# A four-layer graph network on one core: another written order of tiles, x loaded by slabs, some tiles of layer 1 multiplied whole

**Profile.** How to read it: one execution, slowest core, us unless ns; L and a number is a source line. 1 busy time by engine, 2 the same in 40 slices (tenths; PEclk the granted TensorE clock), 3 DMA queues, 4 the chain that set the end, 5 groups by cost and what they waited for, 6 DMA issues and landing times.

```text
span 936.2 us, 10864 instructions
## 1 busy us (share of the span) xinstructions
PE 826.5 (88%) x3680; PEld 675.4 (72%) x3680; DVE 692.5 (74%) x1263; ACT 619.6 (66%) x1033; POOL 162.1 (17%) x176
## 2 busy tenths in 40 slices
PE   0399999989874999898799999979699999999998
PEld 0277788877653887676578888858488888788886
DVE  5775867779887866888886566579955655699996
ACT  4778976647996755878766645477644544577774
POOL 3212212111232100203221111043300200000000
PEclk9989999999995999989999999999899999999999
DMA  9999998767471465677676555569356555599990
GB/s 376 421 422 422 420 403 307 265 227 273 175 280 69 156 235 194 270 279 266 264 270 225 181 224 207 198 226 381 125 212 224 192 208 193 203 379 379 387 373 23
DMA packets 34760, 246.54 MB, mean 263 GB/s; under 512 B 3856, under 2 KB 3984, under 8 KB 5136
## 3 DMA queue, kind: packets, MB, share of 16 engines
q1 hardware_dynamic: 33552, 243.74, 68.5%
q10 hardware_dynamic: 1152, 2.10, 0.6%
HBM read 243.73 MB, written 2.10 MB: 263 GB/s over the span
## 4 chain that ended last, share of the span: by engine, by line
PE 67%; DVE 16%; ACT 7%; issue 4%; POOL 3%; DMA 3%; SPq 0%; ACTq 0%; POOLq 0%; DVEq 0%
PE acc L1092 20%; PE acc L1095 20%; PE acc L1094 20%; DVE lo L772 7%; PE m_ps L1074 4%; ACT hi L622 2%; DVE stats L776 2%; DMA raw<-adj_tiles 2%; ACT h L645 1%; PE o_ps L1074 1%; DVE relu_o L796 1%; ACT staged L735 1%; POOL raw L1208 1%; DMA bias<-biases 1%; ACT raw L629 1%
## 5 line engine op out<-in xcount | busy, mean ns | idle before, releaser
L772 DVE TENSOR_TENSOR lo<-raw,hi 128x1024 fp32r<-128x1024 f32 x404 | 486.9, 1230 | 168.8 <-ACT hi L622 162.2
L622 ACT CAST hi<-raw 128x1024 fp32r<-128x1024 f32 x404 | 416.8, 1050 | 237.3 <-PE acc L1095 231.8
L1092 PE MATMUL acc<-hi,s_hi 128*128 128x512 f32 x1024 | 413.2, 404 | 49.7 <-DVE lo L772 34.5
L1094 PE MATMUL acc<-lo,s_hi 128*128 128x512 f32 x1024 | 405.2, 396 | 0.0
L1095 PE MATMUL acc<-hi,s_lo 128*128 128x512 f32 x1024 | 405.1, 396 | 0.0
L1092 PEld LDWEIGHTS acc<-hi,s_hi 128*128 128x128 f32 x1024 | 196.6, 192 | 101.0 <-DVE lo L772 45.8
L1095 PEld LDWEIGHTS acc<-hi,s_lo 128*128 128x128 f32 x1024 | 196.0, 191 | 42.4
L1094 PEld LDWEIGHTS acc<-lo,s_hi 128*128 128x128 f32 x1024 | 196.9, 192 | 39.9
L1208 POOL TENSOR_TENSOR raw<-raw,ident 128x128 f32<-128x128 f32 x64 | 50.3, 815 | 175.4 <-DMA raw<-adj_tiles 98.6
L645 ACT ACTIVATE h<-x,ln_bias,ln_scale 128x128 f32<-128x128 f32 x128 | 52.7, 483 | 38.7 <-POOL ln_bias L1189 37.1
L1187 POOL TENSOR_TENSOR ln_scale<-var_eps,minus_half 128x4 f32<-128x4 f32 x24 | 34.5, 1437 | 188.6 <-DVE minus_mean L786 188.6
(11 more groups left out here) (130 smaller groups left out, 511.3 us busy)
## 6 DMA issues: line engine op xcount, KB each, us to landing
raw<-adj_tiles SPq DMA_DIRECT2D x202, 1024.0 KB, 4.9
raw<-adj_rows SPq DMA_DIRECT2D x28, 1024.0 KB, 10.6
x<-x_rows SPq DMA_DIRECT2D x1, 2048.0 KB, 7.6
out_rows<-x ACTq DMA_DIRECT2D x8, 256.0 KB, 4.4
w<-weights SPq DMA_DIRECT2D x1, 256.0 KB, 7.7
bias<-biases SPq DMA_DIRECT2D x1, 192.0 KB, 8.1
```

Source lines behind the costliest of these rows:

```text
L622: nc.scalar.copy(hi[:, u % SPLIT, :], raw[:, SLOT[n], hh * UNIT:(hh + 1) * UNIT]).then_inc(hi_ready, 1)
L772: nc.vector.tensor_tensor(lo[:, u % SPLIT, :], src, hi[:, u % SPLIT, :].bitcast(FP32), ALU.subtract).then_inc(lo_ready, 1)
L1092: nc.tensor.matmul(acc[bank][:], s_hi[layer % 2][:, j, :], a, start=run not in started, stop=False)
L1094: nc.tensor.matmul(acc[bank][:], s_hi[layer % 2][:, j, :], b, start=False, stop=False)
```

**Timings so far.**

| What | Value |
|---|---|
| Time, median of 3 runs | 938.36 us (936.8 to 938.96) |
| Profiled execution: own time / span | 937.99 us / 936.2 us |
| PE busy | 826.5 us (88%), 3680 matmuls |
| DVE / ACT / POOL busy | 692.5 (74%) / 619.6 (66%) / 162.1 (17%) |
| DMA | 246.54 MB, mean 263 GB/s |
| Mean granted TensorE clock | 0.968 |

**Reference program.**

```python
h = relu(layernorm(x)); x = x + L0(h)   # and so on for L1, L2, L3
L0: A = adj + I;  D = 1/sqrt(sum(A, axis=1));  relu((A * D[:,None] * D[None,:]) @ (h @ W) + b)
L1: h -> mobius_matvec, mobius_add, logmap0 (norms, logs, tanh by row);  adj @ that;  expmap0, relu, ...
L2: the same normalized A as in L0;  (A_norm @ h) @ W.T + b
L3: relu(adj @ (h @ W))
```

**Patch.** Four things change. The order of tiles is written out as a list, and so is the order of the first loads. The list has 236 tiles, 20 of them with two jobs (before: 202 tiles, 54 with two jobs). Thirteen of the tiles that serve layer 1 alone (`WHOLE`) are not split: PE multiplies the raw float32 tile by the unsplit `stage` in one float32 matmul per 128 rows. `x` is loaded slab by slab among the other loads instead of whole at the start. Four tiles (`BY_ADDING`) are row-summed on DVE instead of PE, the row sums have three buffers instead of one, and eleven row pieces instead of five are summed on DVE. `plan` picks the open step with the longest remaining chain, in place of a fixed class and the order of loading.

```diff
+BY_ADDING = {(4, 2), (5, 1), (7, 1), (7, 4)}
+SPLIT_ORDER = """
+    10:0p 30:0p 00:0p 20:0p 21:0p 11:0p 31:0p 40:0p 41:0p 50:0p 51:0p 22:0p 32:0p 42:0p 52:0p 60:0e 33:0p 61:0e 62:0e 43:0p
...
+    57:0e 67:0e 56:0e 47:0e 36:0e 12:0e 13:0e 37:0e 27:0e 24:0e 26:0e 23:0e 25:0e 15:0e 16:0e 17:0e 14:0e 07:0e1p 17:1p
+    02:0e 04:0e1p 06:0e1p 05:0e1p 14:1p 15:1p 03:0e1p 24:1p 16:1p 27:1p 01:0e 13:1p 25:1p 02:1p 12:1p 23:1p 36:1p 35:1p
+    34:1p 67:1p 37:1p 26:1p 01:1e 47:1p 46:1p 11:1e 00:1e 10:1e 21:1e 32:1e 57:1p 45:1p 22:1e 33:1e 56:1p 20:1e 40:1e2p
...
+"""
+FIRST_ORDER = """
+    0.0 0.1 0.2 00 0.3 10 0.4 0.5 0.6 1.0 1.1 1.2 1.3 21 1.4 30 11 1.5 2.0 20 2.1 31 2.2 2.3 22 40 2.4 41 3.0 50 51 33 32
...
+"""
+WHOLE_AT = {(1, 1), (1, 2), (1, 4), (1, 5), (2, 0), (2, 2), (2, 3), (2, 4), (3, 4), (4, 1), (4, 2), (4, 4), (7, 0)}
+WHOLE = {g for g, (i, c, jobs, _) in enumerate(TILE_ORDER) if [layer for layer, _ in jobs] == [1] and (i, c) in WHOLE_AT}
...
-BY_VECTOR = {(i, k) for i, n in ((0, 2), (1, 2), (2, 1)) for k in range(1, 3 * n, 3)}
+BY_VECTOR = {(0, 1), (0, 2), (0, 3), (0, 5), (0, 6), (1, 2), (1, 4), (2, 1), (3, 1), (4, 0), (4, 2)}
...
+def with_x(loads):
+
+    out = [("x", 0)]
+    for n in loads:
+        if n[0] == "piece" and n[2] == 0:
+            out.append(("x", n[1] + 1))
+        out.append(n)
+    return out
...
-JOB, SUMS, LOAD, LANDS_AFTER, FIRST_ISSUE, HANDOVER = 1.36, 0.91, 2.5, 2.1, 7.5, 0.06
+JOB, WHOLE_JOB, SUMS, LOAD, LANDS_AFTER, FIRST_ISSUE, HANDOVER, POW = 1.36, 1.82, 0.91, 2.5, 2.1, 2.6, 0.06, {1: 1.3, 2: 1.7, 3: 2.3, 4: 2.9}
...
-            name = min((n for n in names if waiting[n][1] <= at), key=lambda n: (urgency_of(n), waiting[n][1]))
+            name = min((n for n in names if waiting[n][1] <= at), key=lambda n: (-rest[n], waiting[n][1]))
...
-        row_part = hT
+        row_part = [hT, *o_sb]
...
-            sp.dma_start(x[:], x_in).then_inc(consts_landed, 16)
+            sp.dma_start(rows(x, 0), rows(x_in, 0)).then_inc(x_landed[0], 16)
...
+            def add_rows(i, own, this):
+                total = row_part[i % SUM_BANKS]
...
+                for t in range(2 if first else 0, TILES - 1):
+                    link(row_step, nc.vector.tensor_tensor(total[:], total[:], own[:, t * SLAB:(t + 1) * SLAB], ALU.add))
+                return nc.vector.tensor_tensor(total[:], total[:], own[:, (TILES - 1) * SLAB:], ALU.add)
...
+                if g in WHOLE:
+                    pe.wait_ge(landed[SLOT["tile", g]], 16 * lap(("tile", g)))
+                else:
+                    pe.wait_ge(lo_ready, NO[u] + 1)
...
+                        if g in WHOLE:
+                            at = (hh * 2 + t) * SLAB
+                            last = nc.tensor.matmul(acc[bank][:], stage(c, hh * 2 + t), raw[:, SLOT["tile", g], at:at + SLAB],
+                                                    start=run not in started, stop=g == RUNS[run][-1] and hh == 1 and t == 1)
```

More of the change, by code:

```diff
@@ L34 @@
 SERIES = [1.0 / 11, 1.0 / 9, 1.0 / 7, 1.0 / 5, 1.0 / 3]
[L40 to L67, removed]
+SUM_BANKS = 3
@@ L70, in tile_order @@
+"""
+FIRST_ORDER = """
+    0.0 0.1 0.2 00 0.3 10 0.4 0.5 0.6 1.0 1.1 1.2 1.3 21 1.4 30 11 1.5 2.0 20 2.1 31 2.2 2.3 22 40 2.4 41 3.0 50 51 33 32
+    3.1 42 3.2 3.3 52 60 61 44 4.0 70 62 4.1 43 63 71 4.2 53 5.0 55 65 72 54 73 5.1 66 74 64 6.0 77 76 75
+"""
 def tile_order():
     tiles = []
[L74 to L131, removed]
@@ L132, in tile_order, with first_loads @@
-    return tiles
+    for word in SPLIT_ORDER.split():
+        at, jobs = word.split(":")
+        i, c = int(at[0]), int(at[1])
+        jobs = tuple((int(a), "part" if b == "p" else "end") for a, b in zip(jobs[::2], jobs[1::2]))
+        tiles.append((i, c, jobs, c < i and jobs[0][0] == 0))
+    return tiles
+def first_loads():
+    return [("piece", int(word[0]), int(word[2])) if "." in word else ("tile", int(word[0]), int(word[1]))
+            for word in FIRST_ORDER.split()]
 TILE_ORDER = tile_order()
@@ L141, in tile_at @@
     return next(g for g, t in enumerate(TILE_ORDER) if t[:2] == (i, c) and layer in [j for j, _ in t[2]])
-SUMMED = [[g for g, t in enumerate(TILE_ORDER) if t[0] == i and t[3]] for i in range(SLABS)]
+SUMMED = [[g for g, t in enumerate(TILE_ORDER) if t[0] == i and t[3] and t[:2] not in BY_ADDING] for i in range(SLABS)]
+ADDED = [[g for g, t in enumerate(TILE_ORDER) if t[0] == i and t[3] and t[:2] in BY_ADDING] for i in range(SLABS)]
+ADDING = {g for tiles in ADDED for g in tiles}
+WHOLE_AT = {(1, 1), (1, 2), (1, 4), (1, 5), (2, 0), (2, 2), (2, 3), (2, 4), (3, 4), (4, 1), (4, 2), (4, 4), (7, 0)}
+WHOLE = {g for g, (i, c, jobs, _) in enumerate(TILE_ORDER) if [layer for layer, _ in jobs] == [1] and (i, c) in WHOLE_AT}
+HALVES = [u for u in range(UNITS) if u // 2 not in WHOLE]
+NO = {u: n for n, u in enumerate(HALVES)}
 def piece_segments(i):
@@ L224 @@
           tanh=1.5, stats=1.5, ln=1.8, h=1.7, send=0.1, turn=1.2, x=1.9, s_hi=0.65, s_lo=0.7)
-JOB, SUMS, LOAD, LANDS_AFTER, FIRST_ISSUE, HANDOVER = 1.36, 0.91, 2.5, 2.1, 7.5, 0.06
-IN_LINE = {"piece", "stats0", "ln0", "rows", "row_sum", "deg", "deg1", "dpow", "sum", "turn", "relu", "postpow", "post", "tanh", "x",
+JOB, WHOLE_JOB, SUMS, LOAD, LANDS_AFTER, FIRST_ISSUE, HANDOVER, POW = 1.36, 1.82, 0.91, 2.5, 2.1, 2.6, 0.06, {1: 1.3, 2: 1.7, 3: 2.3, 4: 2.9}
+IN_LINE = {"piece", "add_rows", "stats0", "ln0", "rows", "row_sum", "deg", "deg1", "dpow", "sum", "turn", "relu", "postpow", "post", "tanh", "x",
            "stats", "ln", "h", "turn_h", "hT", "times_w", "m", "dot", "send"}
@@ L245, in plan, with step @@
     previous = {}
-    def step(engine, urgency, name, *after, us=None):
+    def step(engine, name, *after, us=None):
         kind = (engine, name[0])
@@ L252, in step @@
             previous[kind] = name
[L253 to L256, removed]
+        total[name] = (engine, US[name[0]] if us is None else us, after)
+        waiting[name] = [set(after), 0.0]
+        for a in after:
             follows.setdefault(a, []).append(name)
-        if not left:
-            open_steps[engine].append(name)
     follows = {}
@@ L264, in end @@
         ended[name] = at
-        for other in follows.pop(name, []):
+        for other in follows.get(name, []):
             left, ready = waiting[other]
@@ L273, in plan @@
     for i in range(SLABS):
-        step("DVE", 0, ("stats0", i), "consts")
-        step("POOL", 0, ("ln0", i), ("stats0", i))
-        step("ACT", 0, ("h0", i), ("ln0", i), *([("s_lo", 0, i - 2)] if i >= 2 else []))
+        step("DVE", ("stats0", i), "consts", ("landed", ("x", i)))
+        step("POOL", ("ln0", i), ("stats0", i))
+        step("ACT", ("h0", i), ("ln0", i), *([("s_lo", 0, i - 2)] if i >= 2 else []))
         for k in range(len(PIECES[i])):
@@ L280, in plan @@
             if (i, k) in BY_VECTOR:
-                step("DVE", (1, LOADS.index(load)), load, ("landed", load), us=sum(0.15 + (b - a) / 965 for _, _, a, b in runs))
+                step("DVE", load, ("landed", load), us=sum(0.15 + (b - a) / 965 for _, _, a, b in runs))
             else:
-                step("ACT", (1, LOADS.index(load)), load, ("landed", load), us=sum(0.2 + (b - a) / 1130 for _, _, a, b in runs))
+                step("ACT", load, ("landed", load), us=sum(0.2 + (b - a) / 1130 for _, _, a, b in runs))
@@ L284, in plan @@
         own = ("tile", tile_at(i, i, 0))
[L285 to L291, removed]
@@ L292, in plan @@
-        step("DVE", 0, ("s_lo", 0, i), ("s_hi", 0, i), us=1.2)
+        free_again = [("deg", i - SUM_BANKS)] if i >= SUM_BANKS else []
+        for g in ADDED[i]:
+            step("DVE", ("add_rows", g), ("landed", ("tile", g)), *free_again, us=2.1 if g == ADDED[i][0] else 2.8)
+        step("DVE", ("rows", i), ("landed", own), *free_again, *[("add_rows", g) for g in ADDED[i]], us=2.8 if ADDED[i] else 2.1)
+        step("DVE", ("row_sum", i), ("rows", i), *[("piece", i, k) for k in range(len(PIECES[i]))],
+             *[("unit", 2 * g + 1) for g in SUMMED[i]])
@@ L293, in plan @@
+        step("PE", ("deg", i), ("row_sum", i), *([("deg1", i - 1)] if i else []))
+        step("DVE", ("deg1", i), ("deg", i))
+        step("POOL", ("dpow", i), ("deg1", i))
+        step("ACT", ("s_hi", 0, i), ("dpow", i), ("h0", i), us=1.3)
+        step("DVE", ("s_lo", 0, i), ("s_hi", 0, i), us=1.2)
     for g, (i, c, jobs, sums) in enumerate(TILE_ORDER):
         load = ("tile", g)
-        at = (1, LOADS.index(load))
         eye = i == c and jobs[0][0] in (0, 2)
         if eye:
-            step("POOL", 0, ("eye", g), ("rows", i) if jobs[0][0] == 0 else ("landed", load))
+            step("POOL", ("eye", g), ("rows", i) if jobs[0][0] == 0 else ("landed", load))
@@ L299, in plan @@
         for u in (2 * g, 2 * g + 1):
[L300 to L303, removed]
+            after = [("unit", u - 1)] if u else []
+            if g in WHOLE:
+                after.append(("landed", load))
+            else:
+                n = NO[u]
```

(169 more changed lines are left out.)

31 lines of the change are left out of this document (17 added, 14 removed).

**Effect.** Faster: a run takes 4.6% less time than it did.

The changed kernel takes 895.72 us (median of 4 runs, 888.96 to 896.54) against 937.93 us before: a ratio of 0.9543, with a 95% interval of 0.9496 to 0.959. The profiled execution took 888.96 us, with a span of 887.2 us. It is the fastest of the four; the others took 895.6 to 896.5 us at a mean granted clock of 0.990 to 0.992, where this one had 0.996. So some 7 us of the difference between the two profiles come from that one execution.

What follows compares the result with a forecast made beforehand. The prediction took PE to bound the kernel, busy for 826 of 936 us. Its terms were 938 + 5 (PE work) - 5 (start) - 35 (waits) - 8 (low clock), about 895 us, with a range of 870 to 930.

Steps and rivals of the forecast that it cites:

- PE bounds the kernel and its idle time is what can shrink: Whole kernel: PE is busy for 826 of 936 us, and most of its 110 idle us stand in five waits.
- PE work grows by 5 us: Products and row sums on PE: 26 whole units add about 12 us, 32 matmuls fewer take away about 7.
- x by slabs takes 4 to 5 us off the start: Kernel start: some 1.8 of 2.1 MB no longer load before the first pieces, saving 4 to 5 us at 376 GB/s.
- The 70 us of waits behind the start halve: PE waits after the start: new order fills the turn between layers 0 and 1, whole tiles relieve DVE; minus 35 us.
- Steadier work returns 8 us of low clock: PE clock, which falls to 0.62 near 300 us while PE is idle: steadier work returns about 8 us.
- The way to a slower time, DVE setting the pace near 960 us: Layers 1 and 2: DVE sets the pace, no waits are saved, 25 us are added; chance of slower 0.11.
- The whole tiles work by relief: Turn from layer 0 to layer 1: whole tiles relieve DVE there, within the 35 us off the waits.

**Why the prediction was right.**

The main cause of the 42 us: the written order of tiles together with the new rule for the order of steps on each engine. From a kernel with the old order and the old rule (934.7 us) to one with both new, and still every tile split (908.5 us), 26.2 us were measured. With the order go the order of the first loads and the four tiles whose rows are summed on DVE; no run took these apart. The 13 whole tiles of layer 1 bring another 12.8 us (908.5 to 895.7), and x by slabs with the small edits to the row sums the first 3.

The prediction said 895 us, and 895.72 us were measured. The number is closer than the reasoning: the sum has no term for the rule, so it would have given 895 us with the old rule as well, where 960.64 us were measured. That it came out within 1 us is in part luck. Term by term:

- **PE bounds the kernel and its idle time is what can shrink: right.** PE was idle for 109.7 us before and 72.0 us after, in the profiled executions.
- **PE work grows by 5 us: right.** Half a tile multiplied whole (a unit) was priced from the diff's table. In the trace 16 records of whole products stand one behind the other in 6.87 us, 0.43 us each, and a unit has four: 1.72 us against 1.28 for a split one, or 11.4 us for 26 units. Taken off are 32 matmuls at 0.213 us (20 us over 94), 6.8 us.
- **x by slabs takes 4 to 5 us off the start: right in size, but the start as a whole did not shrink.** With x loaded whole ahead of the pieces again, the kernel took 899.89 us, 4.2 us more, with intervals that just overlap. Yet the first product with a scaled slab starts at 41.5 us, against 41.1 before. In the old order, x by slabs and the small edits to the row sums had brought it to 36.8 us, so the new order costs at the start what x by slabs saves, and the gain lies behind it. PE was busy for 18.2 of the first 60 us after, and for 20.7 before.
- **The 70 us of waits behind the start halve: right in size, 70 to 36.5 us, but the reason was incomplete, and this is the step that failed.** It gave the 35 us to the new order and the whole tiles. With the rule of before put back, the same order and the same whole tiles took 960.64 us: slower than the kernel before, with PE waiting 62.5 us for the split in place of 9.5. With all tiles split the order under the old rule loses 24.2 us (959.0 against 934.7). The rule was in the diff, and the sum had no term for it. In the stretch of layer 1 that was followed step by step, it puts splits between the steps that finish two slabs; the old rule runs those steps first, one slab after the other, on ACT as on DVE, and PE has nothing to multiply for 6.8 us.
- **Steadier work returns 8 us of low clock: about right.** The prediction gave no working for this term. PE's busy time fell by 11.3 us though it had 4.6 us more to do, so 15.9 us came back in the profile. That execution was 6.8 us faster than the median; if all of this was clock, about 9 us are typical. The kernel with x loaded whole again has the same work for PE and was profiled close to its median (900.03 us): its PE was busy for 819.6 us, which gives 11.5 us. This split of the term is an estimate; no run changed the clock alone.
- **The way to a slower time, DVE setting the pace near 960 us: it did not happen, and where this time was measured, the cause was another.** DVE was busy for 759.5 us, of the 770 foreseen, and the kernel took 895.72 us all the same. With the rule of before put back it took 960.64 us with nearly the same work on DVE (766.7 us, 80% of the span in place of 86%). So the amount of work on DVE did not by itself make PE wait; the order of the steps did, and the waits for the split are spread from 60 to 840 us and not confined to layers 1 and 2. That the time fits is luck.

The whole tiles work by relief, as forecast: with all tiles split, DVE was busy for 162.5 of the 180 us from 300 to 480 us and PE for 159.1; with whole tiles, for 146.3 and 177.7. These two profiles are of the longest and the shortest execution of their kernels, 26.5 us apart, and overstate it; the medians differ by 12.8 us. The Trainium skill, "Perfetto Trace Analysis", section "Identifying the Most-Contended Engine", prefers the share of peak arithmetic and the busy share of weight loads to the busy share of matmuls as measures of how near PE is to its peak. Here the share of weight loads hardly moved (72% before, 73% after), and it reads differently by the kind of product: 16.7 of 20 us in an undisturbed stretch of split products before, but 7.0 of 12 us from 430 to 442 us after, where whole products run and PE is busy for 11.9. Idle time by waits was the better guide.

**What to carry to other kernels.**

Where one engine prepares what another consumes at nearly the same rate (1.23 us of split for 1.28 us of products), a new order of the work and the rule that orders the small steps around it must be judged together: here the order lost 24 us under the old rule and won 17 under the new one. Look through a diff for edits that only change priorities, and give them a term of their own in the sum. Handing work back to the engine that sets the end can still pay if it relieves the engine that feeds it: 11 us more on PE made the kernel 12.8 us shorter, though only while nothing else delayed the feed.

**What the runs showed of the hardware that was not expected.**

A product of 128 x 512 in whole float32 is recorded as two matmul instructions (104 records for 52 products), at 0.43 us of PE for each record and 0.86 us in all, against three of 0.213 us, 0.64 us, for the split form. One run of them in the changed kernel (start, us, line, records):

```profile
319.20 6.87 PE acc L1121 x16
```

Executions of the changed kernel, all alike otherwise, took from 888.96 us at a mean granted clock of 0.996 to 896.54 us at 0.990, and one more on record took 898.39 us at 0.992. The clock does not rank them all (895.62 us was measured at 0.992 too). Two profiles taken alone can therefore misstate a difference by 8 or 9 us.
